# A macaron MoE and attention kernel: attention groups as straight code, other quarter loads, another projection order, 32-column weights, a later fill

## The chip, the cores and the metric

The program runs on one core of a Trainium2 chip. The metric is the device time of one execution in microseconds (us); lower is better. The engines are PE (TensorE), DVE (VectorE), ACT (ScalarE), POOL (GpSimd) and SP (SyncE, which here only issues DMAs).

## The reference

The input `x` is [2, 2048, 256] in fp32, 4096 tokens.

```python
x = x + 0.5 * ffn(layernorm(x))    # top-1 mixture of experts, 8 experts, capacity 512
x = x + attn(layernorm(x))
x = x + 0.5 * ffn(layernorm(x))

def attn(x):                       # 16 heads of 16, causal
    q, k, v = x @ Wq.T, x @ Wk.T, x @ Wv.T
    sim = (q * 16**-0.5) @ k.T
    sim = where(above_diagonal, -max, sim)
    e = exp(sim - max(sim))
    return (e @ v) / (sum(e) + 1e-8) @ Wo.T
```

## The kernel before

The program is a row of stages: `moe` (layer 0), `project`, `attend`, `output`, `moe` (layer 1). Each stage gives every engine a program of its own, and semaphores alone order the engines against each other. On one engine the work runs in the order in which it is written. Each stage ends with a barrier.

**Projection.** `project` runs over 8 blocks `j` of 512 tokens. ACT normalises a block into `ring` (`normalise`), PE turns it (`turn`, 8 transposes), and ACT copies it to `xt` (`copy_turned`). PE multiplies it into q (`qkp[0]`), k (`qkp[1]`) and values (`vp`, which lies in the same PSUM as q). A q or k is stored as three bf16 parts that add up to the fp32 value: ACT writes part 1 (`first_part`), DVE the rest (`split`), ACT part 2 (`second_part`), POOL part 3 (`third_parts`). SP stores the parts to DRAM and, for blocks 0 to 3, loads them back for the first head group with `load_quarter`. Each `load_quarter` call makes 6 DMAs, three for q (48, 32 and 16 partitions of 4 KB) and three for k. From block 2 on, PE also makes "chunks" of scores (`chunk_scores`), and DVE takes the maximum of each (`chunk_maximum`). `maxima` spreads the chunks between the matmuls; two PSUM banks carry them. `PROJECT_CHUNKS` says how many come with q, k and values of a block. A q or k matmul here has 128-column weights and 512 moving columns.

**Attention.** `attend` runs over 8 groups of 4 heads. A group has 40 units (query window `w` of 512, key block `kb` of 128). Per unit PE makes the scores of 4 heads, ACT the exponentials, POOL masks the diagonal, and PE multiplies by the values (`pv`) into one PSUM tile `sums`. At the end of a window ACT copies `sums` to the one buffer `osb` (`window_out`, L1108). SP stores `osb` with `store_window`, 5 DMAs, and ACT may write `osb` again only when the stores of the window before have landed. Between the units, PE and DVE make the maxima of the group to come. The maxima go through DRAM into extra rows of q (`max_rows_in`). SP loads q and k of the next group in four quarters.

The order on SP is written out by hand. Ahead of group 0 SP issues all four quarters of group 1 (24 DMAs), its values, then `fill_slots` (8 DMAs of 520 KB that clear the token slots of the second mixture of experts), and `wo`. Only then comes `step(0, ...)`, whose first item is the store of window 0.

Group 0 and group 7 are straight code. Groups 1 to 6 are three turns of a hardware loop (`Fori`) on PE, DVE, ACT and POOL, whose body holds two groups. SP has groups 1 and 2 as straight code, and two turns for 3 to 6. In the loop the semaphore values and some DRAM addresses come from registers.

Of the kernel before, what the change touches and what calls it, by code (L numbers as in the profile page):

```python
# [21 lines left out]
P = 128  # L22
# [6 lines left out]
KC = D // P  # L29
# [530 lines left out]
def load_quarter(eng, m, b, hg, s, w, which=(0, 1)):  # L560

    for n_of in which:
        buf, dram, rows = ((m.Q[s], m.QK[0], QROWS), (m.K[s], m.QK[1], KROWS))[n_of]
        for r0, n, part, successive in rows:
# [5 lines left out]
            eng.dma_start(buf[r0 * DH:(r0 + n) * DH, w, :, :].rearrange("r h t -> r (h t)"), src)\  # L570
# [32 lines left out]
def project(nc, m, io):  # L603
# [4 lines left out]
    with ExitStack() as st:  # L608
# [32 lines left out]
        def _(dve):  # L641
# [30 lines left out]
            for j in range(BLOCKS):  # L672
# [5 lines left out]
                maxima(j, min(a + 2, a + b - 1))  # L678
                if j + 2 < BLOCKS:
                    mo.shift(dve, j + 2)  # L680
                maxima(j, a + b - 1)
                split(j, 1)
# [38 lines left out]
        def _(act):  # L721
# [30 lines left out]
            normalise(1)  # L752
            for s in range(2):
                nc.scalar.activation(m.V[s][:, :, DH:2 * DH], m.ones_b[:, 0:1].unsqueeze(2)
                                     .to_broadcast([P, QT * GH, DH]), ACT.Copy).then_inc(v_filled, 1)
            for j in range(BLOCKS):
                if j + 1 < BLOCKS:
                    copy_turned(j + 1)
                if j >= 2:
                    act.wait_ge(stored[j % 2], j // 2 * (dmas * 16))  # L760
                first_part(j, 0)
                if j + 2 < BLOCKS:
                    normalise(j + 2)
                second_part(j, 0)
                first_part(j, 1)
                act.wait_ge(v_ready, j + 1)
                nc.scalar.activation(vals[:, j % 2, :, :], vp[:, :, :], ACT.Copy).then_inc(v_out, 1)
                second_part(j, 1)

        @block.tensor  # L770
        def _(pe):
# [14 lines left out]
            def chunks(start, stop):  # L786
                for k in range(start, stop):
                    if k >= 2:
                        pe.wait_ge(max_read, k - 1)
                    chunk_scores(pe, m, 0, k, bank[k % 2], 1).then_inc(max_ready, 1)  # L790
# [3 lines left out]
            for j in range(BLOCKS):  # L794
                s = j % 2
                pe.wait_ge(xt_ready, j + 1)
                if j + 1 < BLOCKS:
                    turn(j + 1)
                for n in range(2):
# [4 lines left out]
                    for co in range(KC):  # L804
                        for c in range(KC):
                            last = pe.matmul(qkp[n][:, co * BLOCK:(co + 1) * BLOCK], w[:, n, c, co * P:(co + 1) * P],
                                             xt[:, s, c, :], start=(c == 0), stop=(c == KC - 1))
                            if (co, c) == (KC - 1, KC - 1):
                                last.then_inc(qk_ready[n], 1)
                            maxima(j, n, co * KC + c, KC * KC)  # L810
                pe.wait_ge(rest1[0], j + 1)
                for t in range(BT):
                    for c in range(KC):
                        last = pe.matmul(vp[:, t, :], xt[:, s, c, t * P:(t + 1) * P], w[:, 2, c, :],
                                         start=(c == 0), stop=(c == KC - 1))
# [67 lines left out]
def attend(nc, m, io):  # L883
    with ExitStack() as st:
# [87 lines left out]
        def groups(eng, body):  # L972

            body(0, 0, True)
# [481 lines left out]
```

## Time and profile before

| | |
|---|---|
| time, three runs | 1257.78, 1260.43, 1261.38 us; median 1260.43 |
| profiled execution | 1261.75 us; span 1259.9 us, so 1.85 us lie around the span |
| mean granted clock of PE | 0.919 of 2.4 GHz |
| busy over the span | PE 1035.7 us (82%), DVE 882.7 (70%), ACT 725.5 (58%), POOL 317.5 (25%) |
| layer 0 of the experts, 0 to 131.9 us | PE busy 67.31 of 131.90 |
| projection, 131.9 to 303.1 us | PE busy 123.92 of 171.20, DVE 97.06 |
| attention, 303.1 to 1107.9 us | PE busy 749.04 of 804.80, DVE 662.48 |
| output and layer 1, 1107.9 to 1259.9 us | PE busy 95.48 of 152.00 |

Busy times say how full an engine is in a stage; the waits and the timelines say what an engine stood still for. PEld is the loading of weights, which overlaps PE. SPq is the queue on which SP issues DMAs. A timeline row gives the start, the time covered, the engine, the line and operation, and in brackets how long the engine was idle before it and what released it.

### The profile page before, as it was taken

How to read it: one execution, taken by the hardware profiler on the slowest of the kernel's cores; microseconds unless marked ns; L12 is line 12 of the kernel's file. 1: busy time of each engine (PE TensorE's matmuls, PEld its weight loads, DVE VectorE, ACT ScalarE, POOL GpSimd, SP SyncE). 2: the span in 40 equal slices, each digit the busy share in tenths (PEclk: the TensorE clock that was granted, in tenths of full speed). 3: DMA queues.
4: the chain of work that ended last, by engine and by line, in shares of the span. 5: the costliest groups of instructions: out<-in, count | busy, mean ns of one | idle time of the engine just before them, and what ended most of it. 6: DMA issues, size and time to landing. Idle time of an engine off the chain costs nothing. (4 is left out here: it accounts for less than half of the span.)

```text
span 1259.9 us, 37478 instructions
## 1 busy us (share of the span) xinstructions
PE 1035.7 (82%) x13720; PEld 529.7 (42%) x13720; DVE 882.7 (70%) x2392; ACT 725.5 (58%) x947; POOL 317.5 (25%) x466
## 2 busy tenths in 40 slices
PE   4456567787729999999989999989999999987374
PEld 2345334342304454454444454444454453374163
DVE  5425435768719999999979999989999995053343
ACT  4443543332516777776766776766777778915261
POOL 3721553321101021021221021221121121132745
PEclk9768788997959999999989999999999999998787
DMA  9364244443240022022112012212102200036252
GB/s 343 131 203 139 75 145 145 162 150 109 89 166 8 5 78 63 8 74 73 34 50 70 27 42 74 66 29 85 36 21 87 75 12 12 6 91 213 93 190 79
DMA packets 87078, 111.97 MB, mean 89 GB/s; under 512 B 29167, under 2 KB 71173, under 8 KB 86606
## 3 DMA queue, kind: packets, MB, share of 16 engines
q1 hardware_dynamic: 78528, 91.25, 22.8%
q0 software_dynamic: 6144, 16.28, 3.8%
q8 instruction: 117, 1.92, 0.6%
q10 hardware_dynamic: 2220, 1.96, 0.5%
q14 instruction: 69, 0.57, 0.1%
HBM read 58.56 MB, written 47.33 MB: 84 GB/s over the span
## 5 line engine op out<-in xcount | busy, mean ns | idle before, releaser
L1117 ACT ACTIVATE at_e<-at_s 128x1024 f32<-128x1024 f32 (+3 forms) x640 | 539.9, 895 | 224.8 <-PE at_s L1271 224.5
L593 DVE TENSOR_REDUCE pm<-at_b 128x1 f32<-128x512 f32 x714 | 468.9, 685 | 38.8 <-PE at_b L582 36.5
L582 PE MATMUL at_b<-k,q 96*32 96x512 bf16 (+3 forms) x4704 | 386.6, 356 | 15.1 <-DVE pm L594 4.8
L1271 PE MATMUL at_s<-q,k 99*32 99x512 bf16 (+3 forms) x5120 | 355.5, 352 | 11.4 <-issue 7.2
L1244 PE MATMUL at_o<-at_e,v 128*32 128x512 f32 (+3 forms) x2560 | 300.4, 533 | 30.0 <-ACT osb L1108 29.9
L594 DVE CUSTOM_DVE_ANT_0 at_junk<-at_b,maskneg 128x128 bf16<-128x128 f32 (+1 forms) x462 | 220.9, 485 | 50.8 <-issue 35.2
L582 PEld LDWEIGHTS at_b<-k,q 96*32 96x32 bf16 x4704 | 133.2, 96 | 260.1 <-DVE pm L593 115.4
L1089 POOL TENSOR_SCALAR_AFFINE_SELECT at_e<-at_e 128x256 f32<-128x256 f32 x256 | 102.5, 406 | 537.9 <-ACT at_e L1117 535.2
L1271 PEld LDWEIGHTS at_s<-q,k 99*32 99x32 bf16 x5120 | 140.4, 97 | 121.0 <-ACT at_e L1117 35.7
L1244 PEld LDWEIGHTS at_o<-at_e,v 128*32 128x32 f32 x2560 | 83.0, 111 | 70.7 <-ACT osb L1108 33.4
L405 POOL DMA_INDIRECT slots<-X,slot x64 | 62.8, 981 | 46.1 <-DVE slot L362 19.3
L393 DVE TENSOR_TENSOR f_ye<-f_xtp,f_be 128x512 f32<-128x512 f32 x32 | 22.1, 692 | 63.7 <-PE f_xtp L555 59.6
L555 PE MATMUL f_xtp<-f_we,f_xet 128*128 128x256 f32 x256 | 64.0, 397 | 0.0
L582 PE MATMUL pr_b<-k,q 96*128 96x512 bf16 (+3 forms) x104 | 34.7, 360 | 34.0 <-DVE pm L593 14.9
L438 ACT ACTIVATE f_xen<-f_xe 128x256 f32<-128x256 f32 x64 | 34.4, 589 | 40.3 <-DMA f_xe<-slots 40.3
L693 POOL TENSOR_TENSOR pr_parts<-pr_rest,pr_parts 128x1024 bf16<-128x1024 f32 x16 | 34.0, 2124 | 89.8 <-ACT pr_parts L744 89.8
L438 ACT ACTIVATE f_xn<-X 128x256 f32<-128x256 f32 x64 | 32.3, 586 | 40.5 <-DVE X L224 40.5
L542 PE MATMUL f_xtp<-ident_f,f_xen 128*128 128x128 f32 x128 | 21.4, 299 | 37.9 <-ACT f_xen L438 37.9
L555 PEld LDWEIGHTS f_xtp<-f_we,f_xet 128*128 128x128 f32 x256 | 48.7, 200 | 6.1 <-ACT f_xet L476 0.3
L1348 DVE TENSOR_TENSOR X<-op_yp,X 128x1024 f32<-128x1024 f32 x8 | 9.8, 1222 | 57.6 <-PE op_yp L1339 57.6
L593 DVE TENSOR_REDUCE pm<-pr_b 128x1 f32<-128x512 f32 x54 | 36.3, 687 | 19.0 <-PE pr_b L582 18.4
L728 ACT ACTIVATE pr_ring<-X 128x256 f32<-128x256 f32 x32 | 16.6, 589 | 55.5 <-DVE X L224 55.5
(118 smaller groups left out, 819.6 us busy)
## 6 DMA issues: line engine op xcount, KB each, us to landing
slots<-empty SPq DMA_DIRECT2D x16, 520.0 KB, 8.8
f_xe<-slots SPq DMA_DIRECT2D x14, 520.0 KB, 8.5
q_parts<-pr_parts SPq DMA_DIRECT2D x8, 768.0 KB, 5.5
q<-q_parts SPq DMA_DIRECT2D x32, 192.0 KB
k_parts<-pr_parts SPq DMA_DIRECT2D x8, 768.0 KB, 9.5
k<-k_parts SPq DMA_DIRECT2D x32, 192.0 KB
f_we<-w_t SPq DMA_DIRECT2D x2, 2048.0 KB, 14.9
slot_rows<-f_ye SPq DMA_DIRECT2D x16, 256.0 KB, 2.1
```

Of the source, the lines that this page charges most:

```text
L393: nc.vector.tensor_tensor(pair, yp[u % 2].rearrange("p (t d) -> p t d", d=D), bias[:, e:e + 1, :].to_broadcast([P, HALF, D]), ALU.add).the ...
L405: nc.gpsimd.indirect_dma_start(out=xs[:, :], out_offset=bass.IndirectOffsetOnAxis(ap=slot[:, i:i + 1], axis=0), in_=m.X[:, i, :], in_offse ...
L438: return nc.scalar.activation(out, row[:, 0:D], ACT.Identity, bias=row[:, SHIFT:SHIFT + 1], scale=row[:, RSTD:RSTD + 1])
L555: last = pe.matmul(yp[u % 2][:, t * D:(t + 1) * D], xet[:, u % 2, c, t * P:(t + 1) * P], weights[:, u * HALF // BT, c, :], start=(c == 0), ...
L582: last = pe.matmul(bank[q:q + cols, 0:width], m.Q[s][0:ROWS, w, h, t % BT * P + q:t % BT * P + q + cols], m.K[s][0:ROWS, c, h, 0:width], s ...
L593: return nc.vector.tensor_reduce(out, bank[:, 0:width], AX.X, ALU.max)
L594: return nc.vector.tensor_tensor_reduce(out=junk[:, 0:width], in0=bank[:, 0:width], in1=m.maskneg[:, WIN - width:WIN], scale=1.0, scalar=N ...
L693: nc.gpsimd.tensor_tensor(parts[:, s, n, 2, :], rest[:, s, n, :], parts[:, s, n, 1, :], ALU.subtract)\
L1089: nc.gpsimd.affine_select(out=tri, in_=tri, compare_op=ALU.is_ge, fill=0.0, base=0, pattern=[[0, GH // 2], [1, P]], channel_multiplier=-1)\
L1117: nc.scalar.activation(ex[n % ERING][:, 2 * half:2 * half + 2, off:WIN], score[half][:, :, off:WIN], ACT.Exp).then_inc(exp_done, 1)
L1244: last = pe.matmul(sums[32 * h:32 * h + 32, off:WIN], V[s][:, kb * GH + h, :], ex[n % ERING][:, h, off:WIN], start=(kb == 0), stop=(kb == ...
L1271: last = pe.matmul(score[half][k:k + COLS, h, off:WIN], K[s][:, kb // BT, hh, key:key + COLS], Q[s][:, w, hh, off:WIN], start=True, stop=True)
```

## The change

Five edits, in four places of the code.

1. `groups` in `attend`, and the same on PE, POOL and SP: the hardware loops become Python loops, so that all 8 groups are straight code with constant semaphore values and addresses.
2. `load_quarter`: the source is walked feature first, then part (`c d x -> d c x`). The rows of a tile land in the order (feature, part) for q and for k alike, so that the sum over rows is the same.
3. `fill_slots` of layer 1 moves on SP from ahead of group 0 to a place inside it, behind the late rows of the maxima and ahead of the store of window 2.
4. The projection's order. On PE `turn(j + 1)` goes from ahead of q of block `j` to behind its k. On ACT `copy_turned(j + 1)` comes behind the first part of k, and `normalise(j + 2)` goes from between the two parts of q to the end of the block. On DVE the small `shift` goes behind the split of k. The two ACTIVATEs that fill the ones columns of `V` go from the front of the stage to its end.
5. Every matmul of q, k and values, and the score chunks of the projection, is written as four matmuls with 32-column weights (`COLS`), each into 32 partitions of the output. Attention's matmuls had 32-column weights already.

```diff
@@ load_quarter @@
-            eng.dma_start(buf[r0 * DH:(r0 + n) * DH, w, :, :].rearrange("r h t -> r (h t)"), src)\
+            eng.dma_start(buf[r0 * DH:(r0 + n) * DH, w, :, :].rearrange("r h t -> r (h t)"),
+                          src.rearrange("c d x -> d c x"))\
@@ project, vector @@
                 maxima(j, min(a + 2, a + b - 1))
+                maxima(j, a + b - 1)
+                split(j, 1)
                 if j + 2 < BLOCKS:
                     mo.shift(dve, j + 2)
-                maxima(j, a + b - 1)
-                split(j, 1)
@@ project, scalar @@
+            for j in range(BLOCKS):
+                if j >= 2:
+                    act.wait_ge(stored[j % 2], j // 2 * (dmas * 16))
+                first_part(j, 0)
+                second_part(j, 0)
+                first_part(j, 1)
+                if j + 1 < BLOCKS:
+                    copy_turned(j + 1)
+                act.wait_ge(v_ready, j + 1)
+                nc.scalar.activation(vals[:, j % 2, :, :], vp[:, :, :], ACT.Copy).then_inc(v_out, 1)
+                second_part(j, 1)
+                if j + 2 < BLOCKS:
+                    normalise(j + 2)
             for s in range(2):
                 nc.scalar.activation(m.V[s][:, :, DH:2 * DH], m.ones_b[:, 0:1].unsqueeze(2)
...
@@ project, tensor @@
-                    chunk_scores(pe, m, 0, k, bank[k % 2], 1).then_inc(max_ready, 1)
+                    chunk_scores(pe, m, 0, k, bank[k % 2], 1, COLS).then_inc(max_ready, 1)
...
                 pe.wait_ge(xt_ready, j + 1)
-                if j + 1 < BLOCKS:
-                    turn(j + 1)
...
                         for c in range(KC):
-                            last = pe.matmul(qkp[n][:, co * BLOCK:(co + 1) * BLOCK], w[:, n, c, co * P:(co + 1) * P],
-                                             xt[:, s, c, :], start=(c == 0), stop=(c == KC - 1))
+                            for k in range(0, P, COLS):
+                                last = pe.matmul(qkp[n][k:k + COLS, co * BLOCK:(co + 1) * BLOCK],
+                                                 w[:, n, c, co * P + k:co * P + k + COLS], xt[:, s, c, :],
+                                                 start=(c == 0), stop=(c == KC - 1))
...
+                if j + 1 < BLOCKS:
+                    turn(j + 1)
                 pe.wait_ge(rest1[0], j + 1)
                 for t in range(BT):
                     for c in range(KC):
-                        last = pe.matmul(vp[:, t, :], xt[:, s, c, t * P:(t + 1) * P], w[:, 2, c, :],
-                                         start=(c == 0), stop=(c == KC - 1))
+                        for k in range(0, P, COLS):
+                            last = pe.matmul(vp[k:k + COLS, t, :], xt[:, s, c, t * P + k:t * P + k + COLS], w[:, 2, c, :],
+                                             start=(c == 0), stop=(c == KC - 1))
@@ attend @@
-        def groups(eng, body):
+        def groups(body):
 
-            body(0, 0, True)
-            with eng.Fori(0, GROUPS // 2 - 1) as i:
-                for s in (1, 0):
-                    body(i * 2 + (2 - s), s, True)
-            body(GROUPS - 1, 1, False)
+            for g in range(GROUPS):
+                body(g, g % 2, g < GROUPS - 1)
@@ attend, sync @@
                 max_rows_in(g, s, False)
-                if not first(g):
+                if first(g):
+                    fill_slots(sp, m, m.XS[1], m.filled[1])
+                else:
                     quarter(3)
...
-            fill_slots(sp, m, m.XS[1], m.filled[1])
             sp.dma_start(m.wo[:, :, :], io["wo_t"].rearrange("(c p) f -> p c f", p=P)).then_inc(m.wo_loaded, 16)
 
             step(0, 0, True, 0)
-            step(1, 1, True, 0, 0, 2)
-            step(2, 0, True, 1, 0, 3)
-            with sp.Fori(0, GROUPS // 2 - 2) as i:
-                step(i * 2 + 3, 1, True, i + 1, 1, i * 2)
-                step(i * 2 + 4, 0, True, i + 2, 1, i * 2 + 1)
+            for g in range(1, GROUPS - 1):
+                step(g, g % 2, True, g // 2, *divmod(g + 1, GROUPS // BATCH))
             step(GROUPS - 1, 1, False, GROUPS // 2 - 1)
```

The order on PE at the start of the projection, before (`pr_xtp` is the turned block, `pr_qp` holds q and then the values, `pr_kp` holds k):

```order
L776 MATMUL pr_xtp<-ident_f,pr_ring 128x128 x16
L806 MATMUL pr_qp<-pr_xt,w 128x512 x4
L806 MATMUL pr_kp<-pr_xt,w 128x512 x4
L814 MATMUL pr_qp<-w,pr_xt 128x256 x8
L776 MATMUL pr_xtp<-ident_f,pr_ring 128x128 x8
```

And in the changed kernel:

```order
L777 MATMUL pr_xtp<-ident_f,pr_ring 128x128 x8
L806 MATMUL pr_qp<-pr_xt,w 32x512 x16
L806 MATMUL pr_kp<-pr_xt,w 32x512 x16
L777 MATMUL pr_xtp<-ident_f,pr_ring 128x128 x8
L818 MATMUL pr_qp<-w,pr_xt 32x256 x32
```

The first q no longer stands behind two turned blocks, and each later turn stands between k and the values.

On ACT at the same place, before (L728 is `normalise`, L754 the ones columns, L735 `copy_turned`, L739 and L744 the first and second parts, L767 the values):

```order
L728 ACTIVATE pr_ring<-X 128x256 x4
L754 ACTIVATE v<-ones_b 128x64x16 x2
L735 ACTIVATE pr_xt<-pr_xtp 128x1024
L739 ACTIVATE pr_parts<-pr_qp 128x1024
L728 ACTIVATE pr_ring<-X 128x256 x4
L744 ACTIVATE pr_parts<-pr_rest 128x1024
L739 ACTIVATE pr_parts<-pr_kp 128x1024
L767 ACTIVATE pr_vals<-pr_qp 128x1024
L744 ACTIVATE pr_parts<-pr_rest 128x1024
```

And in the changed kernel:

```order
L729 ACTIVATE pr_ring<-X 128x256 x4
L740 ACTIVATE pr_parts<-pr_qp 128x1024
L745 ACTIVATE pr_parts<-pr_rest 128x1024
L740 ACTIVATE pr_parts<-pr_kp 128x1024
L736 ACTIVATE pr_xt<-pr_xtp 128x1024
L763 ACTIVATE pr_vals<-pr_qp 128x1024
L745 ACTIVATE pr_parts<-pr_rest 128x1024
L729 ACTIVATE pr_ring<-X 128x256 x4
```

The normalisation no longer stands ahead of the second part of q and the first part of k.

On SP from the last quarter load ahead of group 0, before (`slots` are the slots of layer 1, L850 and L852 are the store of a window):

```order
L570 DMA k<-k_parts 16x2048
L989 DMA at_vr<-values 128x16x64
L109 DMA slots<-empty 128x1040 x8
L1055 DMA w<-wo_t 128x2x256
L850 DMA AT<-osb 16x512 x4
L852 DMA dens_rows<-osb 4x512
```

And in the changed kernel, up to the store of window 2:

```order
L990 DMA at_vr<-values 128x16x64
L1057 DMA w<-wo_t 128x2x256
L854 DMA AT<-osb 16x512 x4
L856 DMA dens_rows<-osb 4x512
L854 DMA AT<-osb 16x512 x4
L856 DMA dens_rows<-osb 4x512
L1002 DMA max_late<-at_mr 16x3x128
L1005 DMA q<-max_late 3x2048
L109 DMA slots<-empty 128x1040 x8
L854 DMA AT<-osb 16x512 x4
```

The 8 fills stand behind two stored windows and the late rows instead of ahead of the first store.

## Rows read from the trace of the kernel before

**Rows 1.** The page: the span and its instructions.
```profile
span 1259.9 us, 37478 instructions
```

**Rows 2.** Timeline of PE in attention: start, length, instruction [idle before <-releaser].
```profile
369.84 1.94 PE L1244 MATMUL at_o<-at_e,v 128*32 128x512 f32 x8 [29.90 <-ACT osb L1108]
...
636.67 1.04 PE L1271 MATMUL at_s<-q,k 99*32 99x512 bf16 x8 [4.05 <-issue]
```

**Rows 3.** Timeline of the SP queue, end of projection and group 0.
```profile
308.05 1.90 SPq L570 DMA_DIRECT2D q<-q_parts  x3
...
313.82 5.97 SPq L570 DMA_DIRECT2D k<-k_parts  x3
...
342.36 19.89 SPq L109 DMA_DIRECT2D slots<-empty  x8
...
363.62 3.15 SPq L850 DMA_DIRECT2D AT<-osb  x4
...
382.33 0.34 SPq L1001 DMA_DIRECT2D max_late<-at_mr  x1
```

**Rows 4.** DMA view of 342.5 to 362 us, in 40 slices.
```profile
GB/s 103 105 264 275 288 201 59 50 50 50 50 50 59 50 59 50 50 50 50 50 59 38 51 44 34 18 394 393 424 410 410 401 418 410 410 418 401 410 418 410
```

**Rows 5.** Timeline of ACT: copies of the output sums (L1108), one per window.
```profile
321.76 0.69 ACT L1108 ACTIVATE osb<-at_o,eps 128x512 f32<-128x512 f32 x1
...
403.68 0.69 ACT L1108 ACTIVATE osb<-at_o,eps 128x512 f32<-128x512 f32 x1
...
450.47 0.69 ACT L1108 ACTIVATE osb<-at_o,eps 128x512 f32<-128x512 f32 x1
...
499.77 0.69 ACT L1108 ACTIVATE osb<-at_o,eps 128x512 f32<-128x512 f32 x1
...
546.81 0.69 ACT L1108 ACTIVATE osb<-at_o,eps 128x512 f32<-128x512 f32 x1
...
595.05 0.69 ACT L1108 ACTIVATE osb<-at_o,eps 128x512 f32<-128x512 f32 x1
...
648.77 0.69 ACT L1108 ACTIVATE osb<-at_o,eps 128x512 f32<-128x512 f32 x1
...
793.30 0.69 ACT L1108 ACTIVATE osb<-at_o,eps 128x512 f32<-128x512 f32 x1
...
844.94 0.69 ACT L1108 ACTIVATE osb<-at_o,eps 128x512 f32<-128x512 f32 x1
```

**Rows 6.** Timelines of DVE and POOL at 475 us.
```profile
475.13 0.88 DVE L1162 TENSOR_TENSOR at_mp<-at_left,at_mp 128x16 bf16<-128x16 f32 x1
...
474.95 1.04 POOL L1070 COPY v<-at_vr 128x1024 f32<-128x1024 f32 x1 [8.90 <-DMA at_vr<-values]
```

**Rows 7.** Timelines of the projection: one row of ACT, the rest of PE.
```profile
136.00 1.02 ACT L735 ACTIVATE pr_xt<-pr_xtp 128x1024 f32<-128x1024 f32 x1 [2.06 <-PE pr_xtp L776]
...
142.10 4.74 PE L806 MATMUL pr_qp<-pr_xt,w 128*128 128x512 f32 x8
...
260.90 1.02 PE L806 MATMUL pr_qp<-pr_xt,w 128*128 128x512 f32 x2
...
278.06 1.10 PE L806 MATMUL pr_qp<-pr_xt,w 128*128 128x512 f32 x2 [0.77 <-ACT pr_vals L767]
```

**Rows 8.** Chain of waits: waiter, line, what for; us, times, longest us.
```profile
PE pr_b L582 <- DMA k<-k_parts: 14.0, 2, 8.2
...
SPq L570 <- DMA k_parts<-pr_parts: 37.6, 4, 10.3
```

**Rows 9.** Timeline of PE: 128-column and 32-column fp32 weights, and what follows each.
```profile
282.61 1.02 PE L806 MATMUL pr_kp<-pr_xt,w 128*128 128x512 f32 x2
283.47 0.33 PE L582 MATMUL pr_b<-k,q 96*128 96x384 bf16 x1
...
322.59 1.03 PE L1244 MATMUL at_o<-at_e,v 128*32 128x512 f32 x8
323.45 0.55 PE L582 MATMUL at_b<-k,q 96*32 96x512 bf16 x8
```

More of the change, by code:

```diff
@@ L755, in _ @@
                                      .to_broadcast([P, QT * GH, DH]), ACT.Copy).then_inc(v_filled, 1)
-            for j in range(BLOCKS):
-                if j + 1 < BLOCKS:
[L758 to L768, printed above, removed]
         @block.tensor
@@ L796, in _ @@
                 pe.wait_ge(xt_ready, j + 1)
-                if j + 1 < BLOCKS:
-                    turn(j + 1)
                 for n in range(2):
@@ L1094, in _ @@
             lay_values(0, 0)
-            step(0, 0, True, 0)
-            with pool.Fori(0, GROUPS // 2 - 1) as i:
-                step(i * 2 + 1, 1, True, i)
-                step(i * 2 + 2, 0, True, i + 1)
-            step(GROUPS - 1, 1, False, GROUPS // 2 - 1)
+            for g in range(GROUPS):
+                step(g, g % 2, g < GROUPS - 1, g // 2)
         @block.scalar
@@ L1126, in _ @@
             act.sem_inc(pv_done, 1)
-            groups(act, step)
+            groups(step)
         @block.vector
@@ L1207, in _ @@
                     chunk(None, 0, number, PROJECTED + number - (number > EARLY_JOB))
-            groups(dve, step)
+            groups(step)
         @block.tensor
@@ L1291, in _ @@
                     chunk(None, 0, number, PROJECTED + number - (number > EARLY_JOB), 1)
-            step(0, 0, True, 1, 1)
-            with pe.Fori(0, GROUPS // 2 - 1) as i:
-                step(i * 2 + 1, 1, True, i + 1, i + 2)
-                step(i * 2 + 2, 0, True, i + 2, i + 2)
-            step(GROUPS - 1, 1, False, GROUPS // 2, None)
+            for g in range(GROUPS):
+                step(g, g % 2, g < GROUPS - 1, g // 2 + 1, (g + 1) // 2 + 1)
             pv(GROUPS - 1, 1, NU - 1)
```

## The prediction, made before the changed kernel ran

> **What bounds the kernel now.** I read the page first, then PE's timeline for gaps, then the queue that PE waited for, then the output copies as a clock of the groups. The profiled execution took 1261.75 us, 1.85 us more than its span [rows 1] and 1.3 us more than the median of the three runs. Attention is dense on PE and DVE, so its time falls only where PE stands still or runs at half clock. There are three such gaps. The first, of 29.9 us, is in group 0: `pv` waits for the ACT copy of the output sums [rows 2], which waits until SP has stored window 0. SP is late because it works through its list in order: the quarter loads of group 1, values, eight fills (19.89 us), `wo`, and only at 363.6 us the first store, though the copy was made at 322 us [rows 3, 5]. The other two gaps are where the hardware loop turns back, near 633 us and in the stretch from 793 to 845 us, which is as long as the other one that holds a turn [rows 5]. The first is 4.05 us, put down to "issue", so no data was missing [rows 2].
>
> The quarter loads are slow for a reason that the DMA view shows. Three k loads took 5.97 us to issue, where the first three of the row took 1.90 [rows 3], and while their backlog drains, the DMA engines move about 50 GB/s; when the fills run alone it is 400 [rows 4]. So a few engines work and the others idle, and whatever is queued behind waits.
>
> The projection suffers from the same loads. PE waits 14.0 us for k quarters, in two waits, and SP waits 37.6 us in four for k's stores to land before it may load [rows 8].
>
> **The change, part by part.**
>
> *Group 0.* I measure between output copies. From the copy of window 0 to that of window 2, group 0 takes 403.68 - 321.76 = 81.9 us. The same stretch takes 499.77 - 450.47 = 49.3 us in group 1 and 595.05 - 546.81 = 48.2 us in group 2 [rows 5]. The excess of 32.6 to 33.7 us holds the 29.9 us stall and the half clock that follows it. What remains of the stall if the loads spread over more engines? The 24 loads then cost what the first three did, 0.63 us each: 15 us from 308, so SP is free at 323 to 325, and the store of window 0 (3.15 us and a landing) is over by about 331, while ACT wants `osb` at 321.76 + 17 = 339. The slack is 8 us, and nothing is left of the stall. **33 us.** If they don't spread, only the 19.89 us of the fills go.
>
> The moved fills issue after the late rows. SP issued these at 382.3, 12.5 us after PE resumed at 369.8 [rows 2, 3]; without the stall that is about 352. The fills carry 4.2 MB, 10.4 us at 400 GB/s and 19.9 us with a backlog. They end by 363 to 372. The store behind them, window 2's, has its copy at about 370 and is needed 40 us later, at the end of window 3. I cost them at nothing; the cover is window 3, and without it they would cost up to 20 us.
>
> *Straight code.* A copy-to-copy stretch over a group boundary takes 546.81 - 499.77 = 47.0 us inside the loop body. Over the two loop-backs it takes 648.77 - 595.05 = 53.7 and 844.94 - 793.30 = 51.6 us [rows 5]. The excesses are 6.7 and 4.6 us. Straight code has no branch there: **11 us**. The boundary of group 0 to 1 is straight code already up to the loop's entry and takes 450.47 - 403.68 = 46.8 us, with no gap. It is also 0.25 us shorter than the one in the loop, which suggests that waits on constants are a little cheaper. A stretch is half a group, and over the 12 halves in the loop that is at most 3 us; the DMA traffic differs too, so I take **1 us**.
>
> A rule of the Trainium skill, "Advanced Engine Details and Errata", section "Control Flow Timing", gives about 51 ns for a branch and about 108 ns for a compare-and-branch. By it the two loop-backs would cost some 0.2 us and the straight code would bring nothing, an estimate of 11 us less than mine. The trace does not agree, with 4.05 us of gap at one of them [rows 2]. What else could be in these gaps is the third rival.
>
> *Values and DVE.* Groups 1, 3 and 5 take 1.06 us more than the even ones in the stretch above. DVE's small operation on the maxima there lasts 0.88 us and ends with POOL's copy of the values, which runs in just that microsecond because its values came late (POOL idled 8.9 us for them) [rows 6]. Values are queued behind two quarters on the same DMA engines. With spread loads the copy comes some 8 us earlier, away from DVE's small operations. Three groups at 1.06 us: **3 us**, with a low end of nothing if it hits another one.
>
> *The projection.* From q of block 0 (142.10) to q of block 7 (278.06) it takes 136 us for seven blocks, 19.4 us each. Block 6, with no quarter in flight, takes 278.06 - 260.90 = 17.2 us [rows 7]. PE's own matmuls are 8 of 0.86 us for q and k, 3.4 us for values and 0.9 us of turning, 11.2 us a block, and from block 4 on 18 chunks of at most a quarter of 0.86 us, 4 us [rows 9].
>
> - Start: `xt` of block 0 is there at 137.0, and q starts at 142.1 because the turn of block 1 stands ahead of it [rows 7]. With the new order q starts at once, at half clock. I take 3 of the 5 us.
> - The 14.0 us of waits for k quarters go, if the loads spread [rows 8].
> - In blocks 4 and 5 ACT's normalisation stood ahead of the first part of k; it no longer does. And the parts of block 5 waited for stores. I give 2 to 3 us each.
> - A loss: PE used to turn the next block while ACT copied the values out of the PSUM that q needs. Now it waits for that copy, of 1.0 us with its two semaphores, less the last chunk: about 1 us per block, 7 us in all.
>
> Block by block I expect 14.4 (half clock at first), 13.2, 15.5, 16, 19, 19 and 18 us, which is 115 us from 137.2, so q of block 7 at 252.3 instead of 278.06: 25.8 us. The 19 for blocks 4 and 5 lies between block 6's 17.2 and the mean of 19.4. I take **25 us**, with ends of 8 and 34 us. The low end leaves the mean block at 19.0 (133 us for seven). The high end is PE's 11.2 + 4 us in every block (106 us).
>
> The 32-column weights cost nothing by rows: eight such instructions, four tiles with 512 fp32 columns, start the next instruction after 0.86 us, as one matmul with 128 columns does [rows 9]. The ones columns go to the end of the stage, where ACT has nothing left before the first exponentials and the end hangs on POOL's third parts and SP's last store; there are two of about 1 us each, so 2 us is what they would cost in the open.
>
> The spread itself is not in this trace. Its bounds are 1.90 us for three loads with nothing behind them and 5.97 us for three with a backlog [rows 3]; I take the first. In the Trainium skill, "DMA: Bandwidth & Descriptors", section "Why a DMA increments its semaphore by 16 and not by 1", a DMA uses the largest number of engines up to 16 that divides the slowest dimension of both sides. By it the 48-row load runs on 3 engines, the 32-row one on 2 and the 16-row one on 16, and feature first all run on 16. The 50 GB/s of the backlog agree.
>
> **Sum.** 33 + 11 + 1 + 3 + 25 = 73 us. Against the profiled execution that is 1261.75 - 73 = 1188.75, and 1.3 us less on the median's footing: about 1188 us.
>
> **Rivals.**
>
> 1. *The projection gains little*, because DVE and the exposed copy of the values bound it once the DMA waits are gone. For it: DVE busy with maxima, statistics and splits in the later blocks, and two PSUM banks only. Against it: 14 us of PE waits on DMA alone. At the low end of 8 us the time is 1188 + 17 = 1205.
> 2. *The loads do not spread.* Then SP reaches the first store 19.9 us earlier and a stall of 10 us stays, with its half clock. The values still collide. The projection keeps its DMA waits and gains about 5 us. That is 1260.4 - 19.9 - 11 - 1 - 5 = 1223. Against it: one dimension of 16 features comes first on the source, and 16 divides all three tiles.
> 3. *The boundary gaps stay*, since something else than the jump causes them, such as a fetch that any fresh code needs at that place. Then 11 us are missing: 1199. Against it: group 0 to 1, and the first pass through the loop body, are fresh code and have no gap.
> 4. *Slower.* Straight code makes every engine stall for its instructions at each group. It decides against the change when the seven boundaries cost more than the 73 us, so above 10.4 us each, where the worst seen is 6.7. At 11 us each the time would be 1265. The first three groups of the trace, all fetched afresh, speak against it.
>
> **How the numbers follow.** The forecast as told gets 64 in 100, for 1180 to 1197. Rival 1 gets 16, rival 3 gets 7, rival 2 gets 6 and rival 4 gets 1. The other 6 are for a projection near its high end, 1179 and a little below. The range is 1177 to 1206: it takes in rivals 1 and 3 and the high end, and leaves out rivals 2 and 4. Every case but rival 4 is faster by far more than 0.3% (3.8 us), which is about what a measurement can tell from no change here. So faster gets 0.98, same 0.01, slower 0.01.
>
> **What would show it.** Of group 0: no PE gap above 1 us before window 1's copy, SP's 24 quarter loads issued in 14 to 19 us, the fills after the late rows. Of the loops: no gap of 3 us at any group boundary, and boundary stretches near 47 us throughout. Of the values: groups all near 48.2 us for the two windows. Of the projection: q of block 0 at 137 us, no PE wait on `k_parts`, stores landing in about 4 us, and a distance of about 115 us to q of block 7. I am wrong if the copy of the values holds PE for more than 2 us a block, if the fills delay the early rows of group 1, or if instruction fetches open new gaps.

## Result and profile after

The changed kernel takes 1195.77 us (median of 4 runs, 1194.68 to 1196.15), beside 1260.84 us for the kernel before in the same session. The ratio is 0.9487 [0.9471, 0.9504], so it is faster by 65 us. The forecast was 1188 us with a range of 1177 to 1206.

The profiled execution took 1196.15 us at a mean granted clock of 0.943. The page of the changed kernel begins so (it answers to [rows 1]):

```profile
span 1194.4 us, 35820 instructions
## 1 busy us (share of the span) xinstructions
PE 1025.4 (86%) x14800; PEld 499.2 (42%) x14800; DVE 880.5 (74%) x2392; ACT 724.6 (61%) x947; POOL 317.4 (27%) x466
```

Against the table of before, the span is 65.5 us shorter while DVE, ACT and POOL are busy as long as before and PE 10 us less (the mean granted clock rose from 0.919 to 0.943). So most of this is time in which the engines stood still.

To see where it went I use the copies of the output sums as marks, as [rows 5] did. ACT's timeline after, the copies of windows 0 and 2 of group 0 and of window 0 of group 1, and the last copy of all:

```profile
301.10 0.69 ACT L1104 ACTIVATE osb<-at_o,eps 128x512 f32<-128x512 f32 x1
...
349.27 0.69 ACT L1104 ACTIVATE osb<-at_o,eps 128x512 f32<-128x512 f32 x1
...
396.14 0.69 ACT L1104 ACTIVATE osb<-at_o,eps 128x512 f32<-128x512 f32 x1
...
1037.49 0.69 ACT L1104 ACTIVATE osb<-at_o,eps 128x512 f32<-128x512 f32 x1 [1.17 <-PE at_o L1240]
```

The same marks in the profile of every kernel give the stretches that all later sections use (us). "Start" is the span's start to the first copy, "group 0" the copy of its window 0 to that of its window 2, "groups 1 to 7" the first copy of group 1 to the first of group 7, and "tail" the last copy to the span's end. Two stretches are not in the table since no kernel changed them: from group 0's window 2 to group 1 (46.8 to 46.9) and the windows of group 7 (70.0 to 70.3).

| kernel | span | start | group 0 | groups 1 to 7 | tail |
|---|---|---|---|---|---|
| before | 1259.9 | 321.8 | 81.9 | 586.3 | 153.1 |
| after | 1194.4 | 301.1 | 48.2 | 571.3 | 156.9 |
| gain | 65.5 | 20.7 | 33.7 | 15.0 | -3.8 |
| forecast | 73 | 25 | 33 | 15 (11 + 1 + 3) | 0 |

Group 0 came out as forecast. So did the sum of groups 1 to 7, but there a gain above the forecast and one below it cancel, as the experiments show. Of the missing 7.5 us, 4.3 are in the projection and 3.8 in the tail, which the sum did not speak of.

**Group 0.** The SP queue after (it answers to [rows 3]), the first of the quarter loads, `wo`, the first store, the late rows and the fills:

```profile
287.65 1.83 SPq L570 DMA_DIRECT2D q<-q_parts  x3
...
304.31 1.37 SPq L1057 DMA_DIRECT2D w<-wo_t  x1
305.80 2.46 SPq L854 DMA_DIRECT2D AT<-osb  x4
...
327.92 0.34 SPq L1002 DMA_DIRECT2D max_late<-at_mr  x1
...
329.66 8.23 SPq L109 DMA_DIRECT2D slots<-empty  x8
```

The 24 loads issue in 16 us (287.65 to 303.79), and the first store starts 4.7 us after its copy instead of 41.9. While the fills run, the DMA view of 329.7 to 350 us answers to [rows 4], and it shows 400 GB/s from the start:

```profile
GB/s 16 205 410 426 410 393 385 393 402 434 410 377 385 410 410 410 402 443 402 402 402 385 90 57 25 16 0 16 0 0 0 0 0 0 0 32 0 0 0 0
```

**Projection.** What PE waited for from 131.9 to 283 us, after (it answers to [rows 8]; waiter, line, what for; us, times, longest):

```profile
PE pr_xtp L777 <- ACT pr_ring L729: 19.4, 1, 19.4
PE pr_b L583 <- DVE pm L594: 10.2, 13, 2.8
PE pr_qp L806 <- ACT pr_vals L763: 7.0, 7, 1.2
PE pr_b L583 <- DVE pm L595: 4.7, 5, 2.0
```

The same view of the kernel before, from 131.9 to 303.1 us, had these rows beside those of [rows 8]:

```profile
PE pr_xtp L776 <- ACT pr_ring L728: 24.9, 3, 19.3
PE pr_b L582 <- DVE pm L593: 14.9, 15, 2.8
...
PE pr_b L582 <- DVE pm L594: 4.8, 5, 2.4
PE pr_qp L806 <- ACT pr_vals L767: 2.8, 4, 1.6
```

The 14.0 us for k quarters are gone, and so is ACT's late normalisation (24.9 to 19.4). The wait for the values' copy rose from 2.8 to 7.0 us. The waits for DVE's maxima fell from 19.7 only to 14.9. That they are what now holds the projection is a reading so far; the experiment on DVE below tests it.

**Tail.** The POOL timeline of before, the first scatter of results in layer 1:

```profile
1211.48 0.97 POOL L427 DMA_INDIRECT out<-f_ye,f_xe  x1 [13.44 <-DVE f_ye L398]
```

And of after:

```profile
1145.71 0.97 POOL L427 DMA_INDIRECT out<-f_ye,f_xe  x1 [17.11 <-issue]
```

Before, POOL starts as soon as DVE has the rows ready. After, it stands idle 3.7 us longer and for "issue", with its data there: DVE starts on the first rows at 1139.31 us, 6.4 us before POOL starts, where the kernel before had 1.4 us between the two (1210.10 and 1211.48). The tail is 3.8 us longer.

### The profile page after: what moved, and what is told of

Same layout as the page of the kernel before. It is cut to its first block and busy times, and to the rows that moved or that the text cites. A ratio compares the mean times of both kernels' runs of the same rounds, so it can differ in the third digit from the quotient of the medians.

```text
span 1194.4 us, 35820 instructions
## 1 busy us (share of the span) xinstructions
PE 1025.4 (86%) x14800; PEld 499.2 (42%) x14800; DVE 880.5 (74%) x2392; ACT 724.6 (61%) x947; POOL 317.4 (27%) x466
## 5 line engine op out<-in xcount | busy, mean ns | idle before, releaser
L583 PE MATMUL at_b<-k,q 96*32 96x512 bf16 (+3 forms) x4704 | 382.2, 352 | 14.4 <-DVE pm L595 5.0
L1267 PE MATMUL at_s<-q,k 99*32 99x512 bf16 (+3 forms) x5120 | 351.3, 348 | 4.8 <-ACT at_e L1113 3.4
L1267 PEld LDWEIGHTS at_s<-q,k 99*32 99x32 bf16 x5120 | 137.8, 97 | 121.8 <-ACT at_e L1113 39.2
L583 PE MATMUL pr_b<-k,q 96*32 96x512 bf16 (+3 forms) x416 | 35.2, 349 | 15.2 <-DVE pm L594 10.2
L700 POOL DMA_INDIRECT X<-slot_rows,slot x32 | 32.5, 1017 | 56.8 <-POOLq L241 48.3
```

Source lines behind the costliest of these rows:

```text
L583: last = pe.matmul(bank[q:q + cols, 0:width], m.Q[s][0:ROWS, w, h, t % BT * P + q:t % BT * P + q + cols], m.K[s][0:ROWS, c, h, 0:width], s ...
L700: nc.gpsimd.indirect_dma_start(out=m.X[:, i, 0:D], out_offset=None, in_=m.Y[:, :], in_offset=bass.IndirectOffsetOnAxis(ap=m.slot[:, i:i + ...
L1267: last = pe.matmul(score[half][k:k + COLS, h, off:WIN], K[s][:, kb // BT, hh, key:key + COLS], Q[s][:, w, hh, off:WIN], start=True, stop=True)
```

## Experiments

All ratios are to the kernel before, run on the same chip in the same session.

**One edit at a time, on the kernel before.** First the loops alone, attention as straight code on PE, POOL, ACT, DVE and SP:

```diff
-            with pe.Fori(0, GROUPS // 2 - 1) as i:
-                step(i * 2 + 1, 1, True, i + 1, i + 2)
-                step(i * 2 + 2, 0, True, i + 2, i + 2)
+            for g in range(GROUPS):
+                step(g, g % 2, g < GROUPS - 1, g // 2 + 1, (g + 1) // 2 + 1)
```

> The kernel before with attention as straight code on all engines, nothing else of the change. If the hardware loop's jumps cost what the output copies say, the two long stretches (53.7 and 51.6 us) fall to about 47 us, the groups become 11 us shorter in all, and the 29.9 us stall of group 0 stays. If the gaps belong to the place and not to the jump, they stay and the time is about 1260. A second question is the end of the program: the changed kernel's output and second expert stage took 156.9 us from the last output copy to the end where the kernel before took 153.1. If a shifted instruction stream of POOL is the cause, the 3.5 us show here too and the time is about 1261 - 11 + 3.5 = 1253; if not, about 1250.

Measured: 1251.14 us (1248.6 to 1251.69, 4 runs) beside 1258.19, ratio 0.9940 [0.9921, 0.9959]. The profile shows start 319.8, group 0 82.1, groups 1 to 7 573.1, tail 158.0. ACT's timeline of this kernel, at the place where the first loop-back was (the copies of windows 2 and 3 of group 2 and of window 0 of group 3):

```profile
593.49 0.69 ACT L1099 ACTIVATE osb<-at_o,eps 128x512 f32<-128x512 f32 x1
633.22 0.69 ACT L1099 ACTIVATE osb<-at_o,eps 128x512 f32<-128x512 f32 x1
640.34 0.69 ACT L1099 ACTIVATE osb<-at_o,eps 128x512 f32<-128x512 f32 x1
```

That is 46.85 us where before had 53.7 [rows 5], and all boundaries are like it. The two loop-backs cost 6.9 + 4.8 = 11.7 us, and groups 1 to 7 gain 13.2 in all. That settles rival 3: the gap goes with the loop, since the same work at the same place has none in straight code. The DMA queues of the kernel before, from 633 to 637 us, where PE stood idle for 4.05 us [rows 2], show what came in just then:

```profile
q14 instruction: 4, 0.03, 2.6%
q8 instruction: 1, 0.02, 1.9%
```

In the kernel with the loops alone, the same place (626 to 630 us) has no instruction packet at all. So the gap goes together with a burst of instruction fetches; that PE or another engine stood waiting for one of them is the likely cause, and not shown packet by packet. But 4.9 us of the gain are lost again in the tail, with POOL's first scatter late as in the kernel after:

```profile
1201.03 0.97 POOL L427 DMA_INDIRECT out<-f_ye,f_xe  x1 [18.16 <-issue]
```

So the loss in the tail comes with the straight code and with none of the other edits: their tails are 152.2 to 153.5 us.

Next the loads alone, feature first:

```diff
-            eng.dma_start(buf[...].rearrange("r h t -> r (h t)"), src)\
+            eng.dma_start(buf[...].rearrange("r h t -> r (h t)"), src.rearrange("c d x -> d c x"))\
```

> The kernel before with the quarter loads feature first, nothing else. If the loads then spread over all DMA engines: three quarter loads issue in about 1.8 us each time in group 0, PE's stall in group 0 shrinks to the part that the fills cause (fills of 8 to 10 us begin near 304 us of the old clock count, the first store goes out near 335, so under 1 us of stall is left), the k waits of the projection (14.0 us) go, and group 1, 3 and 5 lose 1 us each. That is 33 + 14 + 3 = 50 us at the most, 1211; with the projection bound by DVE instead, about 1220. If they do not spread, nothing changes.

Measured: 1221.99 us (1221.55 to 1222.61), ratio 0.9715 [0.9699, 0.9731]. Start 313.4, group 0 52.2, groups 1 to 7 584.0, tail 153.5. One edit of one line brings more than half of the whole gain, and most of it in group 0 (29.8 us), though the fills still stand ahead of the first store. SP issues three of the loads in 1.83 us now, and the fills in 9.41. PE's stall of 29.9 us is down to 1.10 us.

Then the projection's order alone, with 128-column weights (the edit on PE is shown; those on ACT and DVE are as in the change):

```diff
-                if j + 1 < BLOCKS:
-                    turn(j + 1)
...
+                if j + 1 < BLOCKS:
+                    turn(j + 1)
                 pe.wait_ge(rest1[0], j + 1)
```

> The kernel before with the projection's new order alone (128-column weights, old loads). The new order starts q of block 0 at 137 instead of 142 us and frees ACT for the first part of k, and it exposes the copy of the values to PE by about 1 us a block. If the DMA waits bound the projection, it ends at most 5 us earlier, and the time is 1256 to 1260. If the order alone carries the gain of the projection (20.7 us), the time is about 1240.

Measured: 1253.88 us (1249.1 to 1256.65, 7 runs), ratio 0.9965 [0.9948, 0.9982]. Start 315.5, a gain of 6.3 us in the profiled execution, which was the slowest of the seven; the median gained 4.3. Group 0 and the tail are unchanged. PE still waits 13.7 us for k quarters (from 131.9 to 298 us):

```profile
PE pr_b L582 <- DMA k<-k_parts: 13.7, 2, 7.3
PE pr_b L582 <- DVE pm L593: 10.1, 13, 2.8
```

Loads alone gain 8.4 us in the start and order alone 6.3, but both together gain 20.7. Each hides the other's: with late quarters PE waits whatever the order, and with early quarters in the old order PE waits for DVE instead (24.3 us in the projection of the kernel with the loads alone, 14.9 with both). The longest of these waits is not DVE's own work. It is the old order on ACT, as three rows of block 2 in the kernel with the loads alone show:

```profile
179.10 2.07 ACT L729 ACTIVATE pr_ring<-X 128x256 f32<-128x256 f32 x4 [5.34 <-DVE X L224]
...
183.16 1.22 DVE L650 SCALAR_TENSOR_TENSOR pr_rest<-pr_kp,pr_parts 128x1024 f32<-128x1024 f32 x1 [3.84 <-ACT pr_parts L740]
...
184.65 0.40 PE L583 MATMUL pr_b<-k,q 96*128 96x256 bf16 x1 [4.99 <-DVE pm L595]
```

ACT stands idle for the data of its normalisation, the first part of k waits behind it, DVE's split of k waits for that part, and PE for DVE. Block 2 takes 22.2 us here and 16.4 in the kernel after.

Then the later fill alone:

```diff
                 max_rows_in(g, s, False)
-                if not first(g):
+                if first(g):
+                    fill_slots(sp, m, m.XS[1], m.filled[1])
+                else:
                     quarter(3)
...
-            fill_slots(sp, m, m.XS[1], m.filled[1])
             sp.dma_start(m.wo[:, :, :], ...
```

> The kernel before with the later fill alone. The eight fills took 19.9 us of SP's list ahead of the first store. If the rest of the stall is the backlog of the quarter loads, SP stores window 0 near 344 us, the stall falls from 29.9 to about 10 us, and the time is about 1241. If the fills only waited for that same backlog, the stores wait for it too, and the stall stays at 20 us or more: about 1250.

Measured: 1248.58 us (1246.81 to 1252.92, 5 runs), ratio 0.9930 [0.9910, 0.9951]. Group 0 takes 69.7 us, a gain of 12.2 and not the 19.9 us that the fills took in [rows 3]. The SP queue of this kernel shows what stands there now:

```profile
334.70 5.75 SPq L570 DMA_DIRECT2D k<-k_parts  x3
...
340.97 12.22 SPq L1056 DMA_DIRECT2D w<-wo_t  x1
...
373.26 8.49 SPq L109 DMA_DIRECT2D slots<-empty  x8
```

The one load of `wo`, 256 KB, takes 12.22 us to issue. The fills of before had not been slow by themselves (8.49 us here, once the backlog is gone); they stood in the backlog of the quarter loads, and whatever comes next in the list stands in it. Window 1's copy still waits 18.07 us for a store in this kernel.

**The tail.** The theory after the first kernel was that POOL waits for its own instructions. Straight code makes POOL's instruction list longer (eight groups are written out instead of four), so that the point where the next piece of it has to be fetched falls elsewhere in the program. In the Trainium skill, "Runtime: NRT & Kernel Launch", section "Instruction fetch mechanics", an engine gets its instructions in blocks of 16 KiB by a DMA queue of its own, and crossing into the next is said to be mostly hidden. The rival was that the token scatter is late by the other engines' timing. To tell them apart, 64 instructions that do nothing but count a semaphore stand on POOL at the start of attention, where it is idle:

```diff
+            for _ in range(64):
+                pool.sem_inc(passed, 1)
             pool.sem_inc(m.norm_done, 1)
```

> The changed kernel with 64 more instructions on POOL (semaphore increments that nobody reads), at the front of attention, where POOL waits anyway. Nothing else. In the changed kernel POOL's first scatter of the output starts 3.6 us later than in the kernel before, counted from the last output copy, put down to issue, and an instruction packet lands on the DMA engines 2 us before it, amid the slot loads. If the cause is that straight code moved the end of an instruction block to just that place, 64 instructions move it away: the scatter starts near 104.6 us again and the time falls by 3.5 us, to about 1192. If the cause is in the data (slots, fills, output), nothing changes: 1195.8.

Measured: 1191.18 us (1190.89 to 1191.67), ratio 0.9449 [0.9425, 0.9473]; after stood at 0.9487. Start 300.7, group 0 48.2, groups 1 to 7 571.2, tail 152.2 instead of 156.9. Adding instructions makes the kernel 4.6 us faster, as expected if the place of the instructions matters. The scatter waits for its data again:

```profile
1140.44 0.97 POOL L427 DMA_INDIRECT out<-f_ye,f_xe  x1 [12.50 <-DVE f_ye L398]
```

The DMA queues from 1142 to 1144 us, in the kernel after:

```profile
q1 hardware_dynamic: 629, 0.63, 96.8%
q14 instruction: 1, 0.01, 1.1%
```

And in the padded one, where the scatters are under way already:

```profile
q1 hardware_dynamic: 455, 0.45, 69.2%
q0 software_dynamic: 60, 0.17, 23.1%
```

An instruction packet arrives in the kernel after about 2 us before POOL goes on, at 1143.6 us, while the slot loads fill the DMA engines (96.8% on q1). It is the second one: both kernels have a q14 packet near 1139.9 us, and only the late one has another before the scatter. The kernel with the loops alone shows the same pair, and the kernel before, which is not late, has one packet. The view does not say for which engine a packet is. Full DMA engines alone do not explain the delay, as q1 is as full when the padded kernel starts its scatter.

The other way round, the changed kernel with POOL's loop put back and all else straight:

```diff
-            for g in range(GROUPS):
-                step(g, g % 2, g < GROUPS - 1, g // 2)
+            step(0, 0, True, 0)
+            with pool.Fori(0, GROUPS // 2 - 1) as i:
+                step(i * 2 + 1, 1, True, i)
+                step(i * 2 + 2, 0, True, i + 1)
+            step(GROUPS - 1, 1, False, GROUPS // 2 - 1)
```

> The changed kernel with POOL's hardware loop put back, straight code on the other engines. POOL idles for most of attention. If the late scatter comes from POOL's longer instruction stream alone, it starts near 104.6 us after the last output copy again and the time is about 1192, as with the 64 instructions. If the turns of POOL's loop cost attention something, the boundary stretches grow above 47 us and eat it up. If the longer streams of the other engines are the cause, nothing changes: 1195.8.

Measured: 1190.46 us (1189.78 to 1191.17), ratio 0.9447 [0.9433, 0.9462]. Groups 1 to 7 take 570.8 us and the tail 152.2. So POOL's loop had cost attention nothing, and its straight code cost the tail 4.7 us. By the Trainium skill, "Runtime: NRT & Kernel Launch", section "Instruction fetch mechanics", a new block is mostly hidden; if the second packet is POOL's next block, it was not hidden here.

**The projection.** The changed kernel with 128-column weights again in q, k, values and chunks:

```diff
-                            for k in range(0, P, COLS):
-                                last = pe.matmul(qkp[n][k:k + COLS, co * BLOCK:(co + 1) * BLOCK], ...
+                            last = pe.matmul(qkp[n][:, co * BLOCK:(co + 1) * BLOCK], ...
```

> The changed kernel with 128-column weights in the projection again, for q, k, values and the score chunks. By the rows both forms stream at the same rate (0.86 us for 512 fp32 columns), and the time stays within 1 us of 1195.8. If the narrow weights help where PE starts after a wait, the projection is 1 to 4 us longer here; if they cost, as much shorter.

Measured: 1195.78 us (1193.19 to 1197.76), ratio 0.9477 [0.9450, 0.9505], beside 0.9487 for after. Start 301.6 beside 301.1. The 32-column weights are worth nothing that can be measured.

Next, on the changed kernel, ACT copies the values in two halves, and the first half of the next q waits for the first alone:

```diff
-                act.wait_ge(v_ready, j + 1)
-                nc.scalar.activation(vals[:, j % 2, :, :], vp[:, :, :], ACT.Copy).then_inc(v_out, 1)
+                for half in range(2):
+                    act.wait_ge(v_ready, 2 * j + half + 1)
+                    nc.scalar.activation(vals[:, j % 2, 2 * half:2 * half + 2, :], vp[:, 2 * half:2 * half + 2, :],
+                                         ACT.Copy).then_inc(v_out, 1)
```

> The changed kernel with ACT's copy of the values in two halves, so that q of the next block may start on the first half's PSUM while the second is copied. PE waited 0.7 to 1.24 us for this copy at the head of each of blocks 1 to 7, 7.0 us in all. If these waits are on the path, the projection ends about 6 us earlier (1190). If DVE bounds the blocks with score chunks, only blocks 1 to 3 gain: about 3 us (1193).

Measured: 1192.27 us (1190.94 to 1193.0), ratio 0.9455 [0.9430, 0.9480]. Start 296.6, a gain of 4.5 us. The time fell by 3.5 us, between the two cases of the expectation. The 7.0 us row is gone from PE's waits, and the waits for DVE are a little longer (15.8 us):

```profile
PE pr_b L583 <- DVE pm L594: 10.0, 12, 2.8
PE pr_b L583 <- DVE pm L595: 5.8, 5, 3.0
```

Last the suspect on DVE. In the kernel after, DVE does the statistics of block `j + 2` and the split of q in one piece while PE stands with both banks full. DVE's timeline after, in block 4:

```profile
202.79 1.40 DVE L198 BATCH_NORM_STATS2 pr_stats<-X 128x6 f32<-128x256 f32 x4
...
205.18 1.23 DVE L650 SCALAR_TENSOR_TENSOR pr_rest<-pr_qp,pr_parts 128x1024 f32<-128x1024 f32 x1
206.32 0.68 DVE L594 TENSOR_REDUCE pm<-pr_b 128x1 f32<-128x512 f32 x1
```

And PE's chunk that waits for the last of these rows:

```profile
207.06 0.63 PE L583 MATMUL pr_b<-k,q 96*32 96x512 bf16 x8 [2.72 <-DVE pm L594]
```

The edit puts the maxima of a chunk between the four statistics, and the small operations behind the split with another maximum between them:

```diff
-                maxima(j, a - 1)
                 if j + 2 < BLOCKS:
-                    moments(j + 2)
+                    dve.wait_ge(x_in[j + 2], 16 * BT)
+                    for i in range(BT):
+                        maxima(j, min(i + 1, a - 1))
+                        mo.one(j + 2, i)
+                maxima(j, a - 1)
                 split(j, 0)
+                if j + 2 < BLOCKS:
+                    maxima(j, min(a + 1, a + b - 1))
+                    mo.combine(dve, j + 2)
```

> The changed kernel with DVE's statistics of a block placed one between two maxima instead of four in a row with the small operations behind them. In blocks 3 to 5 PE stood 2.0 to 2.8 us for a free PSUM bank while DVE did statistics, small operations and a split in one stretch. If this burst is why blocks 4 and 5 took 20.6 and 21.5 us instead of the forecast 19, they fall to about 19 and the time by 3 to 5 us (1191 to 1193). If DVE is simply full in these blocks, nothing is gained.

Measured: 1187.89 us (1187.33 to 1189.18), ratio 0.9423 [0.9398, 0.9448]. Start 292.9, a gain of 8.2 us with the same work. The time fell by 7.9, more than the 3 to 5 us expected. PE's waits:

```profile
PE pr_b L590 <- DVE pm L601: 6.5, 14, 1.0
PE pr_b L590 <- DVE pm L602: 3.5, 5, 1.8
```

They fell from 14.9 to 10.0 us, the longest from 2.8 to 1.8. PE's first q of blocks 4, 5 and 6 in the kernel after:

```profile
197.99 1.07 PE L806 MATMUL pr_qp<-pr_xt,w 128*32 128x512 f32 x8 [1.18 <-ACT pr_vals L763]
...
218.63 1.07 PE L806 MATMUL pr_qp<-pr_xt,w 128*32 128x512 f32 x8 [0.81 <-ACT pr_vals L763]
...
240.12 1.07 PE L806 MATMUL pr_qp<-pr_xt,w 128*32 128x512 f32 x8 [0.97 <-ACT pr_vals L763]
```

And with the statistics spread:

```profile
195.99 1.06 PE L819 MATMUL pr_qp<-pr_xt,w 128*32 128x512 f32 x8 [1.18 <-ACT pr_vals L776]
...
213.83 1.06 PE L819 MATMUL pr_qp<-pr_xt,w 128*32 128x512 f32 x8 [0.61 <-ACT pr_vals L776]
...
232.00 1.07 PE L819 MATMUL pr_qp<-pr_xt,w 128*32 128x512 f32 x8 [0.97 <-ACT pr_vals L776]
```

Blocks 4 and 5 take 20.6 and 21.5 us after, and 17.8 and 18.2 here, while block 6 takes 17.5 in both. Another 2.0 us came before block 4, of which 0.9 lie before q of block 0, where the edit changes no work. So the edit is worth 7.3 us from q of block 0 to q of block 7.

PE's waits for DVE explain 4.9 of them. Most of the rest is the clock that a long wait costs. PE's k of block 5, after and with the statistics spread, each behind its wait for DVE of 2.83 and 0.80 us:

```profile
228.99 1.80 PE L806 MATMUL pr_kp<-pr_xt,w 128*32 128x512 f32 x8
```

```profile
222.14 1.03 PE L819 MATMUL pr_kp<-pr_xt,w 128*32 128x512 f32 x8
```

From 224.2 to 228.2 us PE is busy for 1.17 us after, and from 228.2 to 232.4 the granted clock is 0.61 of 2.4 GHz, so partly at the half. Here it stays at 1.00. Over blocks 4 and 5 the mean granted clock is 0.92 after and 1.00 here, and PE is busy 34.3 us in them after and 31.6 here, for the same matmuls. The edit spreads the statistics and also lets the split go ahead of the small operations; how much each of the two brings was not tried.

**All three repairs together**, the copy in halves, the spread statistics and the 64 instructions:

> The changed kernel with all three repairs: 64 more instructions on POOL, the values copied in halves, the statistics between the maxima. Alone they gave 4.6, 3.5 and 7.9 us. If they hit different waits, the sum holds: 1195.8 - 16.0 = about 1180. If the halves and the statistics free the same DVE-bound time, about 3 us less: 1183.

Measured: 1179.96 us (1178.66 to 1181.27, 5 runs), ratio 0.9369 [0.9356, 0.9382]. Start 287.9, group 0 48.2, groups 1 to 7 571.8, tail 152.0. The gains of the parts are 4.5 + 8.2 + 4.7 = 17.4 us by the stages and the span fell by 17.5, so they add up, as the first case of the expectation had it. It beats the kernel after by 16 us.

## Why the prediction was right or wrong

- *Group 0, 33 us*: right, 33.7. The queue of SP was the cause, by its backlog. The loads alone give 29.8, and the fill's place adds the last 4. That the moved fills cost nothing is right too: no copy of group 0 waits.
- *Straight code, 11 + 1 us*: right for the attention, 13.2 us with the loops alone, 11.7 of it at the two loop-backs, and 1.5 where I took 1. The Trainium skill, "Advanced Engine Details and Errata", section "Control Flow Timing", prices a branch at about 51 ns, and by the estimate from it the two loop-backs cost some 0.2 us; the measured 11.7 us decides. The Trainium skill, "Runtime: NRT & Kernel Launch", section "Instruction fetch mechanics", also says that a taken branch out of the fetched window forces a fetch before the engine can go on. The burst of instruction packets in the gap agrees with it. POOL's loop is not the one that costs, as the run that put it back shows; PE's, ACT's and DVE's were not tried one by one.
- *Values and DVE, 3 us*: the mechanism holds as far as the rows tell, and the size was too large. Groups 1 to 7 take 571.3 us after and 573.1 with the straight code alone, so 1.8 us. That the two terms of groups 1 to 7 sum to the forecast 15 is luck: 1.2 too little in the one, 1.2 too much in the other. With the loads alone, the stretches from window 0 to window 2 of groups 1, 3 and 5 fell from 49.3 to 48.6 us or less, and none of DVE's 16 small operations of that kind takes more than 0.21 us. What is left of the excess, 0.3 us in groups 1, 5 and 6 after, is not explained. POOL's copy of the values comes 9 us ahead of DVE's small operation, which lasts 0.17 us again instead of 0.88 [rows 6]. POOL's timeline after:

```profile
411.58 1.04 POOL L1069 COPY v<-at_vr 128x1024 f32<-128x1024 f32 x1
```

DVE's timeline after:

```profile
420.91 0.17 DVE L1158 TENSOR_TENSOR at_mp<-at_left,at_mp 128x16 bf16<-128x16 f32 x1
```

- *Projection, 25 us*: the mis-sized term, 20.7 measured. The start is right: q of block 0 at 137.1 us, forecast 137.2. PE has no wait for k quarters left, as forecast. The exposed copy of the values is right, 7 us forecast and 7.0 measured. Blocks 0 to 3 came to 14.5, 12.9, 16.4 and 17.1 us where I wrote 14.4, 13.2, 15.5 and 16. The step that failed is "19 for blocks 4 and 5", which I set between two rows instead of working it out: they take 20.6 and 21.5, which is 4.1 of the 5.3 us that q of block 7 comes late. Before, they took 20.6 and 22.4, so the "2 to 3 us each" that I gave them for ACT's normalisation and the stores brought 0.8 us in all. ACT's normalisation did stand in the way, but in block 2. The gain of the projection came in blocks 2 and 3, which fell from 25.7 and 23.0 us. Blocks 4 and 5 had waited for DVE all along: 10.4 of the 19.7 us that PE waited for it before lie in them. I had DVE's load as a rival's argument but not its order. DVE does statistics and the split of q in one piece of 3.5 us with only two banks between them, and the wait costs PE its clock besides. Spreading them gives back 2.8 and 3.3 us in just these blocks, 7.3 in all.
- *The tail, 0 us*: the term that the sum left out, a loss of 3.8 us. I wrote that I would be wrong "if instruction fetches open new gaps", and looked for them at the group boundaries alone. The gap opened 108 us behind the last copy, in code that the change doesn't touch, because POOL's list grew. Both the padded kernel and the one with POOL's loop take it away. So POOL's instruction list is shown as the cause. That the wait is for a fetch is inferred from these two and from the packet; which instruction's place decides it, and how much room there is, stays open.
- *Rival 2's price*: wrong, though it did not come to pass. It took the 19.89 us of the fills for what moving them brings; moved alone they bring 12.2. The time of an issue in a backlog belongs to the backlog, not to the DMA that stands in it.
- *32-column weights, 0 us*: right, as far as the time tells.

So the range held the time, and the two misses have the same sign: 4.3 us in the projection and 3.8 in the tail, against 0.7 gained above the forecast in group 0. The range was wide enough for both, though it was made for other reasons.

## What to carry to other kernels

Look first at the rate at which a row of transfers drains, 50 GB/s or 400, and so at how many DMA engines they use: one line that put a dimension of 16 first was worth 36 us, more than all reordering. When one wait goes, work out which engine is late next from its order of work, not only from its load; here a burst of 3.5 us with two buffers between was a stall of 2.7 to 2.8 us, and half clock behind it. And after unrolling, look at the rest of the program for gaps put down to "issue": on an engine that gains nothing by straight code, leave its loop, or shift its instructions.

## What was not expected of the hardware

- The two loop-backs of the hardware loop cost 6.9 and 4.8 us, on the path of dense engines, with five instruction packets in 4 us at the first.
- POOL stood idle 17.11 and 18.16 us where it was 13.44 in the kernel before, in straight code and without a branch, while the DMA engines were full (q1 at 96.8%) and a second instruction packet came. 64 more instructions elsewhere took it away.
- A 256 KB load took 12.22 us to issue behind loads that drained at about 55 GB/s, and 1.37 us behind the same loads feature first.
